# A fused two-layer attention block: maxima subtracted in the key scores' banks, and a new beginning

## The chip, the cores and the metric

The kernel runs on the 8 cores of one Trainium2 chip, one batch on each, with no traffic between the cores. The metric is the device time of the slowest core, in microseconds (us).

## What is computed

Each core has x (256 tokens by 128) and a context of the same size, and computes four residual steps:

```python
x = x + tanh(g_xattn[0]) * L0_xattn(layernorm(x), ctx)    # 16 heads of 8, block mask
x = x + tanh(g_ffn[0])   * L0_ffn(layernorm(x))           # fp6 in blocks of 32, one 128x128 weight
x = x + tanh(g_xattn[1]) * L1_xattn(layernorm(x), ctx)    # 16 heads of 8, bias and padding mask on the keys
x = x + tanh(g_ffn[1])   * L1_ffn(layernorm(x))           # 8 experts, top 2, then a layer norm
```

An attention is `softmax(q k^T * scale + mask) v`, with a projection of the output. In layer 0 image tokens attend in their own chunk of 64, text tokens to all image tokens and causally to text. The softmax subtracts each query's maximum before the exponential. Scores are made in both orders: with queries on the partitions, to find the maximum, and with keys on the partitions, for the exponential and the product with the values.

## The kernel before, in words

Every engine has its instructions in an order written out by hand, one function for each (`@block.sync`, `.tensor`, `.scalar`, `.vector`, `.gpsimd`); they meet by semaphores. In each engine instructions run in order, so a wait also holds what is written behind it.

*Beginning.* SyncE (L240 on) issues x, the constants (`cst`), the query weights of layer 0 (`q0_in`), the key weights (`k0_in`) and more, in this order. ScalarE's queue (L677) issues the context and then, once a blank is written, the mask rows four times, to partitions 0, 32, 64 and 96. TensorE warms up with matmuls on zeros (`keep_warm`, L287, counts in `WARM`), transposes context and normed x, and projects queries, keys and values (L298, L324). `hi` and `lo` are the two rounded parts of the projections.

*Stacks.* `stack_spread` (L300 on) spreads one quarter of the heads (four heads, t = 0 to 3) to 32 partitions each: a matmul with mask rows (L304: 4 rows at partition 32t), in layer 1's keys two of one row (L306, L307), then two with 32 rows (L309) that add `hi` and `lo`. ScalarE or VectorE copies the result to `stacks_sb`. In the stacks' dead rows lie the mask and a place for the maxima.

*Attention* (`attention`, on each engine; heads in groups t of four, i = 0 to 3 in row group 32i). `query_scores` (L334 on) makes a head's scores with queries on the partitions in one of four banks of QS, with two matmuls of 32 rows (L345) and in layer 0 two of 64 columns for the causal part (L350). VectorE finds the maxima (L796, L797; L799 in layer 1) and writes them to `mxp`. When all four heads of a group are done, `max_rows` (L354 on) turns them with two matmuls of 128 rows and 128 columns (L358), VectorE adds the result to the query stack (L805), and only then `key_scores` (L362 on) makes the scores with keys on the partitions (L372, causal L377), which so come out with the maximum subtracted. ScalarE takes the exponential (L634) into P, and `weigh` (L382 on) multiplies with the values (L392), 32 columns of the array for each head, all four heads of a group together. For t = 1 and 2 three warm-ups stand ahead of `max_rows`. Query scores of later groups are written between the key scores.

At the end of an attention two pairs of transposes (L401), a division on VectorE, more transposes and the projection follow; then the norms, the fp6 chain on VectorE, layer 1's key stacks, twelve warm-ups, the transposes of the normed x (L449), the query projection, and layer 1's attention. The experts stand last. ScalarE splits the experts' weights (`split_high`, L611) in quarters, three of them between layer 0's head groups, and GpSimd makes the low parts (L1051).

The functions that the change touches, and what calls them:

## Time and profile before

| | us |
|---|---|
| median of 3 runs | 119.48 (118.91 to 120.67) |
| the profiled execution | 119.71 |
| its span, slowest core (6) | 117.8 |
| spans of the 8 cores | 113.5 to 117.8 |
| granted TensorE clock, mean of core 6 | 0.786 |
| busy on core 6: PE, DVE, ACT, POOL | 98.5, 72.7, 54.7, 46.3 |

The profile is one execution on core 6, with times from the start of its span. The clock is a share of 2.4 GHz; it takes two levels, 1.00 and 0.50. A busy PE is not PE at its peak, since matmuls overlap and their ends are modelled. The chain of waits goes back from the last instruction, at each step to what released it.

### The profile page before, as it was taken

Reading aid. Unit: us, or ns where it says so; the run is one execution under the profiler, and the core shown is the slowest. Engines: PE = TensorE matmul, PEld = TensorE weight load, DVE = VectorE, ACT = ScalarE, POOL = GpSimd, SP = SyncE. Lnnn points to the kernel's source line nnn. Section 1 sums busy time; section 2 is a strip of 40 time slices with the busy share of each in tenths; the row PEclk is TensorE's granted clock in tenths of the full one; section 3 lists DMA queues with packets and bytes.
Section 4 is the critical chain, followed back from the end, with each engine's and each line's share of the span. In section 5 each row is a group of like instructions: output and inputs, shape, how many; then the busy total and the mean of one; then the engine's idle time right before and its main releaser. Section 6 shows DMA issues by size and latency. Waiting matters only on the chain.

```text
span 117.8 us, 2186 instructions; the slowest of 8 cores (113.5 to 117.8 us)
## 1 busy us (share of the span) xinstructions
PE 98.5 (84%) x768; PEld 80.8 (69%) x768; DVE 72.7 (62%) x225; ACT 54.7 (46%) x126; POOL 46.3 (39%) x68
## 2 busy tenths in 40 slices
PE   6949899999698983985599985988799999999750
PEld 6939789786565782861478454447599999999630
DVE  6634197555583796602685674214399949999862
ACT  0523343452941297422309187711279876667000
POOL 7538089986110142299940807000400013233330
PEclk9995875555557999555555599689999999999995
DMA  3995599995000000000000000000000000000001
GB/s 88 179 198 127 195 339 306 298 318 209 17 0 22 0 6 0 6 0 0 0 0 0 0 0 0 6 0 0 0 8 0 0 0 0 0 6 0 0 0 45
DMA packets 3388, 6.99 MB, mean 59 GB/s; under 512 B 785, under 2 KB 2066, under 8 KB 3250
## 3 DMA queue, kind: packets, MB, share of 16 engines
q1 hardware_dynamic: 3202, 6.67, 20.2%
q10 hardware_dynamic: 176, 0.18, 0.7%
q8 instruction: 6, 0.10, 0.3%
q14 instruction: 4, 0.03, 0.1%
HBM read 6.72 MB, written 0.13 MB: 58 GB/s over the span
## 4 chain that ended last, share of the span: by engine, by line
PE 60%; issue 14%; ACT 8%; DVE 6%; DMA 5%; POOL 3%; SPq 1%; POOLq 1%; DVEq 0%; ACTq 0%
PE QS L345 9%; PE W L392 6%; DMA wqo<-in_qo 5%; PE KS L372 3%; PE QS L464 3%; PE QS L470 3%; PE QS L467 3%; PE KS L487 3%; PE KS L287 3%; PE KS L298 3%; ACT w2h L611 2%; PE QS L358 2%; PE W L287 2%; PE KS L488 2%; PE KS L489 2%
## 5 line engine op out<-in xcount | busy, mean ns | idle before, releaser
L634 ACT ACTIVATE P<-KS 128x320 f32<-128x320 f32 (+1 forms) x30 | 13.7, 520 | 16.3 <-PE KS L372 8.2
L345 PE MATMUL QS<-stacks_sb 32*128 32x256 f32 (+1 forms) x64 | 15.0, 446 | 1.8 <-DVE mxp L799 1.0
L345 PEld LDWEIGHTS QS<-stacks_sb 32*128 32x128 f32 x64 | 10.9, 281 | 5.1 <-ACT stacks_sb L625 1.2
L956 DVE TENSOR_TENSOR stacks_sb<-P,stacks_sb 128x512 fp32r<-128x512 f32 x16 | 13.2, 822 | 0.5
L670 ACT ACTIVATE P<-QS,late 128x256 f32<-128x256 f32 x32 | 12.6, 493 | 0.0
L1051 POOL TENSOR_TENSOR w2l<-w2raw,w2h 128x1024 fp32r<-128x1024 f32 x4 | 9.4, 2351 | 7.9 <-ACT w2h L611 7.9
L372 PE MATMUL KS<-stacks_sb 32*128 32x256 f32 (+2 forms) x60 | 9.8, 419 | 3.0 <-DVE mxp L799 1.3
L392 PE MATMUL W<-P,vst 128*32 128x256 f32 (+2 forms) x128 | 11.5, 519 | 0.2 <-ACT P L634 0.2
L287 PE MATMUL QS<-zeros 128*128 128x256 f32 x53 | 10.5, 362 | 1.2 <-DVE zeros L969 1.2
L799 DVE TENSOR_REDUCE mxp<-QS 128x2 fp32r<-128x512 f32 x16 | 10.1, 685 | 2.0 <-PE QS L345 1.9
L487 PE MATMUL KS<-stacks_sb,w2h 128*128 128x256 f32 x32 | 9.7, 304 | 0.7 <-DVE stacks_sb L956 0.7
L287 PEld LDWEIGHTS QS<-zeros 128*128 128x128 f32 x53 | 9.5, 265 | 1.2 <-DVE zeros L969 1.2
L1051 POOL TENSOR_TENSOR w1l<-w1raw,w1h 128x1024 fp32r<-128x1024 f32 x4 | 9.4, 2348 | 1.3 <-ACT w1h L611 1.3
L372 PEld LDWEIGHTS KS<-stacks_sb 32*128 32x128 f32 x60 | 6.9, 274 | 4.1 <-DVE mxp L799 1.6
L464 PE MATMUL QS<-x3h,w1h 128*128 128x256 f32 x32 | 9.1, 283 | 0.0
L470 PE MATMUL QS<-x3l,w1h 128*128 128x256 f32 x32 | 9.0, 282 | 0.0
L467 PE MATMUL QS<-x3h,w1l 128*128 128x256 f32 x32 | 9.0, 281 | 0.0
L488 PE MATMUL KS<-stacks_sb,w2l 128*128 128x256 f32 x32 | 8.9, 279 | 0.0
L489 PE MATMUL KS<-stacks_sb,w2h 128*128 128x256 f32 x32 | 8.9, 279 | 0.0
L1150 POOL TENSOR_TENSOR w1raw<-w1raw 128x256 f32<-128x256 f32 x6 | 4.9, 811 | 9.9 <-DVE w1raw L965 9.8
L805 DVE TENSOR_TENSOR stacks_sb<-QS,stacks_sb 128x256 fp32r<-128x256 f32 x8 | 3.4, 425 | 8.5 <-PE QS L358 8.5
L287 PE MATMUL KS<-zeros 128*128 128x256 f32 x42 | 8.1, 343 | 0.0
(231 smaller groups left out, 235.0 us busy)
## 6 DMA issues: line engine op xcount, KB each, us to landing
w1raw<-in_w SPq DMA_DIRECT2D x4, 512.0 KB, 9.1
w2raw<-in_w SPq DMA_DIRECT2D x1, 2048.0 KB, 16.8
late<-in_late SPq DMA_DIRECT2D x1, 408.0 KB, 9.2
wkv<-in_kv SPq DMA_DIRECT2D x1, 320.0 KB, 10.6
wqo<-in_qo SPq DMA_DIRECT2D x1, 320.0 KB, 10.7
wqo<-in_qo SPq DMA_DIRECT2D x1, 256.0 KB, 6.3
wkv<-in_kv SPq DMA_DIRECT2D x1, 256.0 KB, 6.5
cin<-in_ctx ACTq DMA_DIRECT2D x1, 128.0 KB, 3.1
```

Source lines behind the costliest of these rows:

```text
L287: pe.matmul(dst, zeros[:, 0:128], zeros[:], start=start, stop=True, skip_group_check=True)
L345: last = pe.matmul(dst[:, at:at + nk], qs[l][r, t, qt * 128:qt * 128 + 128], ks[l][r, t, 0:nk], start=qt == 0, stop=True, skip_group_check ...
L372: last = pe.matmul(dst[:, b:e], ks[l][r, t, kt * 128:kt * 128 + 128], qs[l][r, t, a:z], start=kt == 0, stop=True, skip_group_check=True)
L392: last = pe.matmul(WV[t // 2][32 * i:32 * i + 32, a:z], vst[l][:, kt, NT * i + t], P[:, t % 2, i, b:e], start=(kt == 0 and t % 2 == 0), st ...
L464: pe.matmul(dst, w1h[:, w], x3h[:], start=True, stop=False)
L467: pe.matmul(dst, w1l[:, w], x3h[:], start=False, stop=False)
L470: pe.matmul(dst, w1h[:, w], x3l[:], start=False, stop=True).then_inc(s["h_ps"], 1)
L487: pe.matmul(dst, w2h[:, w], hh[:, e % 2, f], start=f == 0, stop=False)
L634: act.activation(P[:, t % 2, i, 0:cols], key_bank(n)[:, 0:cols], ACT.Exp, scale=SCALE).then_inc(s["exp_sb"], 1)
L670: act.activation(hr[:, e % 2, f], QS[:, 2 * (e % 2) + f // 2, (f % 2) * S:(f % 2) * S + S], ACT.Relu, bias=c("b1")[:, k:k + 1]).then_inc(s ...
L956: dve.tensor_tensor(hl[:, e % 2, f], hr[:, e % 2, f], hh[:, e % 2, f].bitcast(F32), ALU.subtract).then_inc(s["hl_sb"], 1)
L1051: pool.tensor_tensor(dst[:, h * n:h * n + n], src[:, h * n:h * n + n], hi[:, h * n:h * n + n].bitcast(F32), ALU.subtract).then_inc(s[signa ...
```

## The change

- *Maxima.* `max_rows` and the VectorE addition go, and with them the ring of banks and the warm-ups ahead of it. VectorE writes the maxima to `row_max`, one column for each head. `less_max` adds two matmuls of 128 rows to a head's key scores, in the bank that these have just been written to: the weights are the head's column of maxima broadcast to 128 columns, what streams is minus the unit matrix (128 and 192 columns in layer 0, 256 and 256 in layer 1). A head's key scores wait for nothing of VectorE; the subtraction waits for the head's own maximum.
- *Order.* TensorE goes by pairs of heads: two query heads, two key heads, a subtraction, half a group's weighing, a subtraction.
- *Mask rows.* One DMA brings them, to partitions 0 to 3; the rest of the tile is zero. The mask matmuls of all stacks have all 128 rows, those of layer 1's keys too.
- *Beginning.* SyncE issues x, then key weights, then query weights; ScalarE's queue issues the constants, the context and the mask rows. Keys are projected, rounded and stacked before queries. `WARM` is 24, 4, 9 where it was 22, 3, 6.
- *Splits.* ScalarE's splits of expert weights move out from between the heads: one after each attention's last copy, the others to the stretch between the attentions; GpSimd makes the first quarter itself. The selector (`wsel`) is loaded early, to columns of P that layer 0 leaves free.

```diff
-WARM = {'load': 22, 'x': 3, 'split': 6, 'rows': ({1: 3, 2: 3}, {1: 3, 2: 3}), 'weighed': 2, 'on': (3, 3), 'fp6': 20, 'lny': 12, 'lnz': 17, 'x3': 3, 'last': 2}
+WARM = {'load': 24, 'x': 4, 'split': 9, 'weighed': 2, 'on': (3, 3), 'fp6': 20, 'lny': 12, 'lnz': 17, 'x3': 3, 'last': 2}
...
-        neg_eye = sb("neg_eye", [128, 128], F32R)
+        minus_eyes = sb("minus_eyes", [128, 3 * 128], F32R)
...
-        def row(name, t, n=NSEG):
+        def row(name):
 
             a, b = ROWS_AT[name]
-            return rows[32 * t:32 * t + n, a:b]
+            return rows[:, a:b]
...
+        def query_bank(n):
+
+            return QS[:, n % 3]
 
         def key_bank(n):
 
-            return KS[:, n % 3] if n < NKEYS - 1 else ring((NT - 1, 3))
+            return (QS[:, 3], KS[:, 2], KS[:, 0], KS[:, 1])[n % 4]
+
+        def counts(l, n):
+
+            return H * l + n + 1
...
-                    ("x_in", xin[:], x), ("cst_in", cst[:], cst_in), ("q0_in", wqo[0][:, 0:NT * 128], qo0[:, 0:NT * 128]), ("k0_in", wkv[0][:, 0:NT * 128], kv0[:, 0:NT * 128]),
+                    ("x_in", xin[:], x), ("k0_in", wkv[0][:, 0:NT * 128], kv0[:, 0:NT * 128]), ("q0_in", wqo[0][:, 0:NT * 128], qo0[:, 0:NT * 128]),
                     ("v0_in", wkv[0][:, NT * 128:], kv0[:, NT * 128:]), ("bv_in", late[:, 0:128], late_in[:, 0:128]),
                     ("o0_in", wqo[0][:, NT * 128:], qo0[:, NT * 128:])):
                 sp.dma_start(dst, src).then_inc(s[name], 16)
...
-                    pe.matmul(dst, row("seg_row", t), row("seg_" + kind, t), start=True, stop=False)
+                    pe.matmul(dst, row("seg_row"), row("seg_" + kind), start=True, stop=False)
                 elif kind == "k":
-                    pe.matmul(dst, row("bias_row", t, 1), kbr[32 * t:32 * t + 1], start=True, stop=False)
-                    pe.matmul(dst, row("seg_row", t, 1), kbl[32 * t:32 * t + 1], start=False, stop=False)
+                    pe.matmul(dst, row("bias_row"), kbr, start=True, stop=False)
+                    pe.matmul(dst, row("seg_row"), kbl[:], start=False, stop=False)
...
+            def query_scores(l, n):
+
...
+                if n >= 3:
+                    pe.wait_ge(s["max_sb"], counts(l, n - 3))
+                r, dst, at = slice(32 * i, 32 * i + 32), query_bank(n), 0
...
-            def max_rows(l, t):
-
-                pe.wait_ge(s["ring_free"], 20 * l + frees((t, 3)))
-                for qt in range(2):
-                    last = pe.matmul(half(ring(("rows", t)), qt), mxp[:, qt, t], neg_eye[:], start=True, stop=True)
-                last.then_inc(s["maxrow_ps"], 1)
-
...
+            def key_scores(l, n):
+
+                t, i = n // NT, n % NT
+                if n >= 4:
+                    pe.wait_ge(s["exp_sb"], (H + 1) * l + n - 3)
+                elif l == 0:
+                    if n == 0:
+                        pe.wait_ge(s["v0_sb"], 2)
+                    else:
+                        column_ready(*(("k", 0, 2), ("k", 0, 3), ("q", 0, 3))[n - 1])
+                else:
+                    column_ready(*(("k", 1, 0), ("q", 1, 3), ("q", 1, 0), ("q", 1, 1))[n])
...
+            def less_max(l, n):
+
+                pe.wait_ge(s["max_sb"], counts(l, n))
+                dst = key_bank(n)
+                for qt in range(2):
+                    w = row_max[:, l, qt, n:n + 1].to_broadcast([128, 128])
+                    if l == 1:
+                        to = dst.rearrange("p (k q) -> p k q", k=2)[:, :, qt * 128:qt * 128 + 128]
+                        of = minus_eyes[:].rearrange("p (k q) -> p k q", k=2)[:, :, 0:128]
+                    elif qt == 0:
+                        to, of = dst[:, 0:128], minus_eyes[:, 0:128]
+                    else:
+                        to, of = dst[:, 128:320], minus_eyes[:, 128:320]
+                    last = pe.matmul(to, w, of, start=False, stop=True, skip_group_check=True)
                 last.then_inc(s["kscores_ps"], 1)
...
+            def weigh(l, t, kt):
+
+                if kt == 0:
+                    pe.wait_ge(s["exp_sb"], (H + 1) * l + NT * t + 4)
+                    if t == 0:
+                        column_ready("q", l, 2)
+                        pe.wait_ge(s[f"v{l}_sb"], 2 * (l + 1))
+                        pe.wait_ge(s["vst_set"], 4)
+                    if t == 2:
+                        pe.wait_ge(s["pvs_sb"], 2 * l + 1)
+                elif t == NT - 1:
+                    pe.wait_ge(s["exp_sb"], (H + 1) * (l + 1))
+                (a, z), (b, e) = q_range(l, kt), columns_of(l, kt)
+                for i in range(4):
+                    last = pe.matmul(WV[t // 2][32 * i:32 * i + 32, a:z], vst[l][:, kt, NT * i + t], P[:, t % 2, i, b:e],
+                                     start=(kt == 0 and t % 2 == 0), stop=(kt == 1 and t % 2 == 1), skip_group_check=True)
+                if kt == 1:
...
-            def attention(l, after):
-
-                for i in range(4):
-                    query_scores(l, 0, i)
-                after(0)
-                for i in range(3):
-                    query_scores(l, 1, i)
-                for t in range(NT):
-                    if t in (1, 2):
-                        keep_warm(WARM["rows"][l][t], WV[t // 2], start=t == 1)
-                    max_rows(l, t)
-                    if t == 0:
-                        after(1)
-                    elif t + 1 < NT:
-                        weigh(l, t - 1)
-                    if t + 1 < NT:
-                        query_scores(l, t + 1, 3)
-                    for i in range(3):
-                        key_scores(l, t, i)
-                    if t + 2 < NT:
-                        query_scores(l, t + 2, 0)
-                        query_scores(l, t + 2, 1)
-                    key_scores(l, t, 3)
-                    if t + 2 < NT:
-                        query_scores(l, t + 2, 2)
+            def attention(l, between):
+
+                for n in range(3):
+                    query_scores(l, n)
+                key_scores(l, 0)
+                between()
+                less_max(l, 0)
+                for p in range(H // 2):
+                    for n in (2 * p + 3, 2 * p + 4):
+                        if n < H:
+                            query_scores(l, n)
+                    for n in (2 * p + 1, 2 * p + 2):
+                        if n < H:
+                            key_scores(l, n)
+                    less_max(l, 2 * p + 1)
+                    if p >= 2:
+                        weigh(l, p // 2 - 1, p % 2)
+                    if p < H // 2 - 1:
+                        less_max(l, 2 * p + 2)
                 turn_weighted(l, 0)
-                weigh(l, NT - 2)
-                for pair in ((0, 1), (2, 3)):
-                    weigh(l, NT - 1, pair)
+                for kt in range(2):
+                    weigh(l, NT - 1, kt)
                 keep_warm(WARM["weighed"], KS[:, 2, 0:S])
...
-                for kind in "qk":
+                for kind in "kq":
                     pe.wait_ge(s[f"{kind}0_lo"], 1)
                     stack_spread(kind, 0, t)
             pe.wait_ge(s["tri_set"], 6)
-            pe.wait_ge(s["rounded"], 1)
-
...
+                last = columns_of(l, 1)[1]
+                for a, z in (columns_of(l, 0), columns_of(l, 1)) if n == H - 1 else ((0, last),):
+                    act.activation(P[:, t % 2, i, a:z], key_bank(n)[:, a:z], ACT.Exp, scale=SCALE).then_inc(s["exp_sb"], 1)
...
+                    if t == 3:
+                        copy(pvs[:, 0], WV[0], "weighed_ps", 4 * l + 2, "pvs_sb")
                     for i in range(4):
                         exp_head(l, t, i)
-                        if (t, i) == (2, 2):
-                            copy(pvs[:, 0], WV[0], "weighed_ps", 4 * l + 2, "pvs_sb")
-                    if l == 0 and t < 3:
-                        split_high(w1h, w1raw, t, "w1_in", "w1h_sb")
-                    elif l == 1 and t < 2:
-                        split_high(w2h, w2raw, 2 + t, "w2_in", "w2h_sb")
                 copy(pvs[:, 1], WV[1], "weighed_ps", 4 * l + 4, "pvs_sb")
+                if l == 0:
+                    split_high(w1h, w1raw, 1, "w1_in", "w1h_sb")
+                else:
+                    split_high(w2h, w2raw, 3, "w2_in", "w2h_sb")
...
+            act.dma_start(cst[:], cst_in).then_inc(s["cst_in"], 16)
             act.dma_start(cin[:], ctx_in).then_inc(s["ctx_in"], 16)
             act.wait_ge(s["rows_blank"], 1)
-            for t in range(NT):
-                act.dma_start(rows_raw[32 * t:32 * t + NSEG], rows_in).then_inc(s["rows_in"], 16)
+            act.dma_start(rows_raw[0:NSEG], rows_in).then_inc(s["rows_in"], 16)
...
+            def maximum(l, n):
+
+                dve.wait_ge(s["qscores_ps"], counts(l, n))
+                src = query_bank(n)
                 if l == 0:
-                    n = n_keys(0, 0)
-                    dve.tensor_reduce(mxp[:, 0, t, to:to + 1], src[:, 0:n], AX, ALU.max)
-                    last = dve.tensor_reduce(mxp[:, 1, t, to:to + 1], src[:, n:n + S], AX, ALU.max)
+                    k = n_keys(0, 0)
+                    dve.tensor_reduce(row_max[:, 0, 0, n:n + 1], src[:, 0:k], AX, ALU.max)
+                    last = dve.tensor_reduce(row_max[:, 0, 1, n:n + 1], src[:, k:k + S], AX, ALU.max)
                 else:
-                    last = dve.tensor_reduce(mxp[:, :, t, to], src.rearrange("p (q k) -> p q k", q=2), AX, ALU.max)
...
+                for n in range(H):
+                    maximum(l, n)
...
+            pool.wait_ge(s["rows_in"], 16)
+            pool.tensor_copy(rows[:], rows_raw[:]).then_inc(s["rows_sb"], 1)
+            for a, w in ((0, 128), (128, 64), (192, 128)):
+                pool.tensor_scalar(minus_eyes[:, a:a + w], ident[:, 0:w], -1.0, None, ALU.mult).then_inc(s["rounded"], 1)
             pool.tensor_tensor(two_ones[:], eye_r[:, ROW_BIAS:ROW_BIAS + 1], eye_r[:, ROW_SEG:ROW_SEG + 1], ALU.add).then_inc(s["two_ones_sb"], 1)
...
+            n = E * FB * 128 // 4
+            pool.wait_ge(s["w1_in0"], 16)
+            pool.tensor_copy(w1h[:, 0:n], w1raw[:, 0:n]).then_inc(s["first_w1h_sb"], 1)
+            low_part(w1l, w1raw, w1h, 0, "first_w1h_sb", 1, "w1l_sb")
```

The order of the matmuls on TensorE, in layer 0's attention. Before, around the maxima's rows of group 2 (L287 are warm-ups, L358 the rows, L392 the weighing, L345 and L350 query scores, L372 key scores):

```order
L345 MATMUL QS<-stacks_sb 128x128
L345 MATMUL QS<-stacks_sb 128x256
L350 MATMUL QS<-causal,eye 128x64 x2
L287 MATMUL W<-zeros 128x256 x3
L358 MATMUL QS<-neg_eye,mxp 128x128 x2
L392 MATMUL W<-P,vst 32x192 x4
L392 MATMUL W<-P,vst 32x128 x4
L345 MATMUL QS<-stacks_sb 128x128
L345 MATMUL QS<-stacks_sb 128x256
L350 MATMUL QS<-causal,eye 128x64 x2
L372 MATMUL KS<-stacks_sb 128x192
```

Now, in the third pair (L375 is the subtraction, L354 and L359 are key scores, L330 query scores):

```order
L354 MATMUL KS<-stacks_sb 128x192
L354 MATMUL KS<-stacks_sb 128x128
L359 MATMUL KS<-eye,causal 128x64 x2
L375 MATMUL KS<-minus_eyes,row_max 128x128
L375 MATMUL KS<-minus_eyes,row_max 128x192
L392 MATMUL W<-P,vst 32x192 x4
L375 MATMUL KS<-minus_eyes,row_max 128x128
L375 MATMUL KS<-minus_eyes,row_max 128x192
L330 MATMUL QS<-stacks_sb 128x128
L330 MATMUL QS<-stacks_sb 128x256
```

What moved: the whole array is used in one place for four heads before, and in two places for each pair of heads now, with half a weighing between them.

The same engine, from the last stacks of layer 0 on. Before:

```order
L304 MATMUL KS<-rows 128x256
L309 MATMUL KS<-w2l,spread_to 128x256 x2
L345 MATMUL QS<-stacks_sb 128x128
L345 MATMUL QS<-stacks_sb 128x256
L350 MATMUL QS<-causal,eye 128x64 x2
L345 MATMUL QS<-stacks_sb 128x128
L345 MATMUL QS<-stacks_sb 128x256
L350 MATMUL QS<-causal,eye 128x64 x2
L345 MATMUL QS<-stacks_sb 128x128
L345 MATMUL QS<-stacks_sb 128x256
L350 MATMUL QS<-causal,eye 128x64 x2
L358 MATMUL QS<-neg_eye,mxp 128x128 x2
```

Now (L294 is the mask matmul, L299 the 32-row ones):

```order
L359 MATMUL QS<-eye,causal 128x64 x2
L294 MATMUL W<-rows 128x256
L299 MATMUL W<-w2l,spread_to 128x256 x2
L294 MATMUL KS<-rows 128x256
L299 MATMUL KS<-w2l,spread_to 128x256 x2
L294 MATMUL KS<-rows 128x256
L299 MATMUL KS<-w2l,spread_to 128x256 x2
L294 MATMUL KS<-rows 128x256
L299 MATMUL KS<-w2l,spread_to 128x256 x2
L375 MATMUL QS<-minus_eyes,row_max 128x128
L375 MATMUL QS<-minus_eyes,row_max 128x192
L330 MATMUL QS<-stacks_sb 128x128
```

What moved: the first key head is scored before the last four stacks (the row L359 on top), and the first subtraction stands right behind them.

## Rows read from the trace of the kernel before

**Rows 1.** Stretches: length, busy time of engines, clock (PEclk), DMA share, GB/s

```profile
21.00:26.00 5.00, 4.98 (x56) 3.91 (x54) 2.73 (x9) 2.52 (x6) 5.00 (x6) 0.50 0.97 299
47.00:52.00 5.00, 5.00 (x33) 4.18 (x32) 2.08 (x9) 1.57 (x4) 2.44 (x3) 0.50 0.01 3
56.00:78.00 22.00, 18.83 (x145) 12.38 (x146) 12.37 (x24) 11.51 (x22) 8.93 (x4) 0.66 0.00 1
68.00:72.00 4.00, 2.95 (x35) 1.96 (x35) 2.91 (x5) 3.30 (x6) 1.51 (x1) 1.00 0.00 0
```

**Rows 2.** Chain that ended last, layer 0's attention: start, length (us), what

```profile
17.59 0.62 PE QS L358 x2
...
21.09 0.94 PE W L287 x3
22.03 0.32 PE QS L358 x2
22.35 1.23 PE W L392 x16
23.58 0.40 PE QS L345
...
24.47 0.29 DVE mxp L796
...
26.05 0.94 PE W L287 x3
...
35.97 0.73 PE KS L287 x2
```

**Rows 3.** Groups of instructions, shapes apart, of VectorE and ScalarE

```profile
L799 DVE TENSOR_REDUCE mxp<-QS 128x2 fp32r<-128x512 f32 x16 | 10.1, 685 | 2.0 <-PE QS L345 1.9
...
L634 ACT ACTIVATE P<-KS 128x512 f32<-128x512 f32 x15 | 8.0, 602 | 8.2 <-PE KS L372 8.2
```

**Rows 4.** Layer 1's attention, in the chain (first two) and the timeline of PE

```profile
56.26 0.93 PE QS L345 x8
...
64.68 1.86 PE W L392 x16
...
69.46 1.07 PE L392 MATMUL W<-P,vst 128*32 128x256 f32 x16 [0.15 <-ACT P L634]
70.47 0.39 PE L372 MATMUL KS<-stacks_sb 32*128 32x256 f32 x3
...
77.83 0.50 PE L287 MATMUL KS<-zeros 128*128 128x256 f32 x2
```

**Rows 5.** The beginning: timeline of weight copies (VectorE), then the chain

```profile
7.94 0.75 DVE L767 COPY natural_q<-wqo 128x128 f32<-128x128 f32 x1 [1.89 <-DMA wqo<-in_qo]
...
12.53 0.45 PE W L304
...
13.66 0.48 ACT stacks_sb L625
...
14.28 0.51 PE QS L345 x7
```

**Rows 6.** Timeline of PE, values of layer 1: L324 whole array, L326 one row

```profile
39.84 0.48 PE L326 MATMUL QS<-r,x3T 1*128 1x128 f32 x2
...
40.67 0.48 PE L326 MATMUL QS<-r,x3T 1*128 1x128 f32 x2
```

**Rows 7.** Timeline, layer 1's key stacks (L306 first) to the transposes (L449)

```profile
47.49 0.58 PE L306 MATMUL QS<-x3l,rows 1*128 1x256 f32 x1
...
48.68 2.93 PE L287 MATMUL KS<-zeros 128*128 128x256 f32 x12
49.58 0.60 DVE L749 TENSOR_SCALAR xn_lny<-x,mv_lny,rstd_lny 128x128 f32<-128x128 f32 x2 [0.82 <-POOL rstd_lny L1037]
51.40 0.63 PE L449 MATMUL W<-cst,xn_lny 128*128 128x128 f32 x2
```

**Rows 8.** Timeline of ScalarE at the end of layer 0's attention

```profile
38.10 0.38 ACT L611 ACTIVATE onT<-QS 128x256 f32<-128x256 f32 x1 [1.65 <-PE QS L440]
```

147 lines of the change are left out of this document (39 added, 108 removed).

## The prediction

> **What bounds the kernel now.** I read the page, then the stretches by clock, then the chain that ended last, then single places. In both attentions TensorE carries the chain, and through most of them at half its clock. In the stretches [rows 1] PE is busy 4.98 of 5.00 us in layer 0, with a granted clock of 0.50, that is 1.2 GHz; in 68:72, in layer 1, it is 1.00, 2.4 GHz. Layer 0's attention does not come out of the low clock although PE hardly rests. What it does there are mostly 32-row matmuls, which use a quarter of the array; the stretch at 68 us at the high clock follows a weighing of 1.86 us [rows 4].
>
> The chain [rows 2] shows the turn for four heads: the warm-ups start at 21.09 and again at 26.05 us, 4.96 us. Of that, warm-up and maxima's rows take 0.94 + 0.32, weighing 1.23, and the other 2.47 us are 32-row matmuls. From 23.58 us four heads in four different row groups go through side by side, and VectorE has the last of them at 24.47: 0.87 us for all four, less the handover. A visit of the whole array between 32-row matmuls is dear beside that: two matmuls of 128 columns take 0.62 us when they stand alone (17.59), and 0.32 us when the array is in that mode already (22.03). So about 0.3 us of each visit is the change there and back.
>
> VectorE and ScalarE have room. A head's maxima take 0.69 us in layer 1, over 512 columns, and layer 0's have 384; an exponential takes 0.60 us [rows 3]. For 16 heads that is at most 11 us of a stage of over 20.
>
> **The change, part by part.** Sums are made against the profiled execution, 119.71 us (span 117.8 us), which is 0.2 us over the median of 119.48.
>
> *The beginning.* Key weights are issued where the query weights were, and the constants go to ScalarE's queue, so both weights are issued one SyncE issue (0.4 us) earlier; the copy of the query weights started at 7.94 us, on its DMA [rows 5]. I take 0.5 us off. Of the removed issues, three were row copies, off the path. Three more warm-ups (0.21 us each at the low clock) stand in front of the stacks but take the place of waiting for the low parts; I count them at nothing (0.6 us if that cover is gone).
>
> *The mask rows with 128 rows.* This looks like a saving of three small DMAs and is the first large cost. Before, the mask matmuls of a stack sit in the stack's own row group, so stacks overlap: four take from 12.53 us to 13.66, when ScalarE copies [rows 5]. Now each stack is whole array, then 32 rows, then whole array again. The trace has this pattern once, at the high clock: two whole-array passes and two one-row passes alternate every 0.83 us (39.84 to 40.67, [rows 6]). A layer-0 stack has one pass fewer, and I take 0.1 off for its columns alone: 0.73 us; at the low clock between 1.2 (only the columns and half the gaps grow) and 1.46 (all doubles), I take 1.3. Layer 0: first stack at 12.5 us as before, four stacks 2.9, three query heads and one key head 0.6 (0.51 for four query heads' first matmuls at 14.28, [rows 5]), four more stacks 5.2 at the low clock, then head 0's subtraction 0.62: 21.8 us.
>
> *The maxima subtracted in the bank.* Removed: four row visits with their wait for VectorE's addition, and two warm-ups of three matmuls. Added: 32 whole-array matmuls per layer, in 14 visits where there were 4. In layer 0 a pair of heads costs 0.87 (two query and two key heads in four row groups) + 0.62 + 0.32 = 1.8 us while nothing is weighed (two pairs, 3.6), and 0.87 + 0.62 + half a weighing 0.61 + 0.62, with 0.05 for the 64 more columns, = 2.75 us after that (five pairs, 13.8). Four heads so take 5.5 us against 4.96. The last pair, the transposes and the last weighing: 0.87 + 0.62 + 0.61 + 0.62 + 1.23 = 3.95. The weighing ends at 21.8 + 3.6 + 13.8 + 3.95 = 43.1 us; before, it ended at 35.97 [rows 2]. That is +7.1. With the 0.5 of the beginning and 1.1 for the part of the second stacks that still runs at the high clock: **+5.5 us** (bounds +8, and -5 if the clock stays high).
>
> *Layer 1's key stacks.* Four stacks ran side by side from 47.49 to the first warm-up at 48.68 us, 1.2 us; twelve warm-ups follow, and the transposes at 51.40 stand behind them, though their input was written by 50.18 [rows 7]. Each stack now alternates two whole-array and two 32-row matmuls: 0.83 us at the high clock, 1.45 to 1.66 at the low one. Four: 3.3 or about 6.0. The twelve warm-ups still follow, so nothing covers it: +4.8 at the low clock, +1.0 at the high. The stretch 47:52 is low [rows 1]: I take **+4.3**.
>
> *Layer 1's attention.* Before: 56.26 to 77.83 us, 21.6 us; the mean clock of 0.66 in 56:78 means that 0.16 / 0.5 of 22 us, 7.0 us, were at the high clock [rows 1]. After, all at the low clock: opening 2.4 (0.93 for four heads at 56.26, a reduction 0.69, a visit 0.73), two pairs of 1.95, five of 0.80 + 0.73 + 0.90 + 0.73 = 3.15 (visits of 256 columns a matmul 0.11 dearer; weighing 1.86 for four heads, [rows 4]), end 4.8: 26.9, +5.3. At the high clock a pair takes about 1.85 (weighing 1.07 for four heads, a group of four heads 0.4 [rows 4]), so that 7.0 us there do what takes 11.9 at the low one, 4.9 us back: +0.4. I take nearer to the latter, **+1.5** (bounds +5.3 and -5.6).
>
> *The rest.* ScalarE no longer splits weights between heads; two splits now stand between the last copy of an attention and the transposed output, about 1 us in a gap that is now 1.65 us (the idle time in the row of [rows 8]): nothing, and 1 each if the gap closes. GpSimd's last low part starts after layer 1's attention and should end just ahead of the root that the next norm wants: nothing, and up to 1 if late. Its copy of the first quarter lies beside the fp6 chain. A key bank is free again after the exponential of the head four back; at 0.6 us each ScalarE is ahead of pairs of 2 to 3 us.
>
> Sum: 119.7 + 5.5 + 4.3 + 1.5 = 131.0, less 0.2 for the median: **130.8 us**.
>
> The alternation of [rows 6] prices a mask matmul by what stands round it. The Trainium skill (TensorE: Matmul & The Clock Gate, "Why this matters for your kernels") says that a matmul with 32 rows takes as long as one with 128 and the gain of few rows is only that tiles run together. If 128 rows merely ended the overlap of the stacks, they would cost some 4 us fewer than I count, and the sum would be near 127.
>
> **Rivals.** *The clock stays high.* Twice in each pair the whole array works now, and that may keep TensorE at 2.4 GHz through both attentions. Against it: stacks and four-head groups are the work in which the clock fell before, and it stayed low through all of layer 0 although warm-ups stood in it. Price, by figures a little over half of those at the low clock, since gaps don't halve: eight stacks 5.8 and what is between them 0.9, pairs of 1.15 and 1.6, end 2.1, so layer 0 ends near 31 us (-5); key stacks +1; layer 1 16 us (-5.6). That is 110 us, the other side, and it is decided by whether the clock at the first pairs is 1.00. The Trainium skill (TensorE: Matmul & The Clock Gate, "Why this matters for your kernels") says to keep TensorE busy without gaps for full throughput; by that rule this rival would hold, as PE will hardly idle. The stretches of [rows 1] disagree with the rule as it stands: PE 4.98 of 5.00 us busy, and the clock at 0.50.
>
> *The changes of mode cost little.* Then visits cost their columns alone: 40 visits by 0.3 are 12 us, and the time is 119, no change. For it: TensorE loads weights beside matmuls where it can, and recorded starts are not array time. Against it: the 0.62 against 0.32 us of the same two matmuls [rows 2], and the 0.83 of [rows 6].
>
> *Layer 1 recovers early.* Its pairs are denser, and before it came back after one weighing. If it does by the third pair: -5, so 126.
>
> *Nothing recovers.* Both layers and the key stacks wholly low, second stacks too: 135 to 136.
>
> **How the numbers follow.** My forecast (128 to 134) 0.45, layer 1 early (123 to 128) 0.2, all low 0.1, no change 0.1, high clock 0.15. Low end: leaving out the high clock and a little more, 117.5; high end 136.5. A difference under 2% cannot be told from none here. Faster by over 2%: 0.15; within 2%: 0.1; slower: 0.75.
>
> **What would show it.** In the profile after: a granted clock of 0.5 from the second stacks to the end of layer 0's weighing; pairs of 2.7 us between subtractions; that weighing ending 5 to 7 us later; layer 1's key stacks over 5 us long, with PE going from whole-array to 32-row matmuls in each; DVE waiting for query scores. Wrong: a clock of 1.0 at the first subtraction, pairs of 1.6 us, or stacks that overlap as before.

## The result, and the profile after

The changed kernel takes 137.24 us (median of 10 runs, 134.61 to 138.97), the kernel before 119.47 beside it (10 runs, 117.70 to 121.75). The ratio is 1.145, 95% interval 1.133 to 1.158. Forecast were 130.8 us and 117.5 to 136.5: the right direction, by the mechanism named, but 17.8 us slower where 11.3 were forecast, and outside the range. Medians here and below hold all runs of a kernel and ratios leave the disturbed ones out, so the two can differ a little. The profiled execution took 136.46 us, with a span of 134.6 on its slowest core, 7. Rows of the changed kernel are of this core.

The page: busy time of engines, the clock in 40 slices, the chain by engine and line, and the largest new group.

```profile
PE 122.2 (91%) x810; PEld 93.3 (69%) x810; DVE 69.6 (52%) x216; ACT 56.1 (42%) x127; POOL 48.0 (36%) x71
...
PEclk9999955555555555555865555555899999999997
...
PE 79%; DMA 5%; issue 5%; DVE 3%; POOL 3%; ACT 2%; POOLq 1%; ACTq 0%; DVEq 0%
...
L375 PE MATMUL KS<-minus_eyes,row_max 128*128 128x256 f32 (+2 forms) x48 | 17.8, 480 | 0.0
```

PE is busy 122.2 us where it was 98.5; the other engines are within 3.1 us of what they were. In the clock's row 21 of the 28 slices up to the experts read 5, the low clock; the first five read 9. The stretches answer to [rows 1]: layer 0's attention, the way from it to the FFN's matmuls, layer 1's key stacks, and layer 1's attention.

```profile
22.00:27.00 5.00, 5.00 (x55) 3.47 (x54) 2.32 (x9) 1.76 (x5) 2.38 (x5) 0.50 0.97 325
...
38.00:54.00 16.00, 14.97 (x74) 11.29 (x74) 10.17 (x46) 7.15 (x16) 5.39 (x7) 0.50 0.01 2
54.00:64.00 10.00, 9.97 (x34) 7.78 (x34) 2.08 (x9) 4.24 (x7) 6.79 (x5) 0.50 0.00 0
...
68.00:94.00 26.00, 25.46 (x156) 14.09 (x154) 10.93 (x19) 10.02 (x19) 4.51 (x2) 0.50 0.00 1
```

The last row is the surprise. Before, the mean clock was 0.66 in this attention [rows 1]; now it is 0.50 in all 26 us, with PE busy 25.46 of 26.00, and on the other cores too but for the first 2 us at most.

The chain in layer 0, over one pair of heads and a little more, beside the turn for four heads of [rows 2]: subtraction (L375), weighing (L392), subtraction, scores.

```profile
26.11 0.67 PE KS L375 x2
26.79 0.59 PE W L392 x8
27.37 0.67 PE QS L375 x2
28.05 0.42 PE QS L330 x2
28.54 0.15 PE QS L330
28.78 0.13 PE QS L335 x4
28.91 0.67 PE KS L375 x2
29.59 0.80 PE W L392 x8
```

A pair takes 28.91 - 26.11 = 2.80 us (forecast 2.75), four heads 5.6 where they took 4.96. In layer 1, by the timeline of PE:

```profile
80.40 0.80 PE L375 MATMUL KS<-minus_eyes,row_max 128*128 128x256 f32 x2
81.13 1.08 PE L392 MATMUL W<-P,vst 128*32 128x256 f32 x8
82.14 0.80 PE L375 MATMUL KS<-minus_eyes,row_max 128*128 128x256 f32 x2
...
83.61 0.80 PE L375 MATMUL KS<-minus_eyes,row_max 128*128 128x256 f32 x2
```

That is 3.21 us a pair, by the price given for 1.2 GHz (3.15). Layer 1's key stacks, beside [rows 7]: each passes from whole-array matmuls (L296, L297) to 32-row ones (L299) and back.

```profile
54.86 0.56 PE L296 MATMUL QS<-x3l,rows 128*128 128x256 f32 x1
55.22 0.41 PE L297 MATMUL QS<-kbl,rows 128*128 128x256 f32 x1
55.56 0.79 PE L299 MATMUL QS<-w2l,spread_to 32*128 32x256 f32 x2
56.28 0.58 PE L296 MATMUL W<-x3l,rows 128*128 128x256 f32 x1
...
60.62 2.93 PE L277 MATMUL KS<-zeros 128*128 128x256 f32 x12
63.35 0.63 PE L442 MATMUL W<-cst,xn_lny 128*128 128x128 f32 x2
```

From 54.86, where the first begins, to 60.62 they take 5.8 us where they took 1.2.

Where the 16.8 us between the slowest cores' spans (117.8 and 134.6) come from, by the first or last start of a kind of matmul on PE:

| | before | after | difference | forecast |
|---|---|---|---|---|
| span's start to layer 0's last weighing | 35.6 | 40.3 | +4.7 | +5.5 |
| to the FFN's matmuls | 11.1 | 13.7 | +2.65 | 0 |
| to the transposes of the normed x | 4.8 | 9.3 | +4.6 | +4.3 |
| to layer 1's first query scores | 4.9 | 4.1 | -0.8 | 0 |
| to layer 1's last weighing | 21.1 | 26.2 | +5.1 | +1.5 |
| to the end | 40.3 | 40.9 | +0.6 | 0 |

Two slowest cores need not be alike, so the medians of the eight cores stand beside this: layer 0's last weighing ends the first part at 33.4 and 40.3 us (+6.9), the way to the FFN's matmuls is 11.2 and 13.2 (+2.0), that to the transposes 4.5 and 6.8 (+2.3), and layer 1's attention 21.1 and 26.3 (+5.2). The spans are 115.7 and 131.1.

### The profile page after: what moved, and what is told of

Its sections match the earlier page's. It is cut to its first block, busy times and chain, and to the rows that moved or that the text cites. A ratio compares the mean times of both kernels' runs of the same rounds, so it can differ in the third digit from the quotient of the medians.

```text
span 134.6 us, 2236 instructions; the slowest of 8 cores (128.8 to 134.6 us)
## 1 busy us (share of the span) xinstructions
PE 122.2 (91%) x810; PEld 93.3 (69%) x810; DVE 69.6 (52%) x216; ACT 56.1 (42%) x127; POOL 48.0 (36%) x71
## 3 DMA queue, kind: packets, MB, share of 16 engines
q1 hardware_dynamic: 3170, 6.55, 17.8%
## 4 chain that ended last, share of the span: by engine, by line
PE 79%; DMA 5%; issue 5%; DVE 3%; POOL 3%; ACT 2%; POOLq 1%; ACTq 0%; DVEq 0%
PE KS L375 12%; PE W L392 10%; PE QS L330 7%; PE KS L277 6%; DMA cin<-in_ctx 5%; PE QS L375 4%; PE KS L299 3%; PE QS L458 3%; PE QS L464 3%; PE KS L481 3%; PE QS L461 3%; PE KS L483 2%; PE KS L482 2%; PE KS L288 2%; POOL w2l L1026 2%
## 5 line engine op out<-in xcount | busy, mean ns | idle before, releaser
L624 ACT ACTIVATE P<-KS 128x320 f32<-128x320 f32 (+4 forms) x26 | 12.4, 491 | 22.0 <-PE KS L375 22.0
L375 PE MATMUL KS<-minus_eyes,row_max 128*128 128x256 f32 (+2 forms) x48 | 17.8, 480 | 0.0
L375 PEld LDWEIGHTS KS<-minus_eyes,row_max 128*128 128x128 f32 x48 | 11.9, 313 | 6.7 <-issue 3.2
L790 DVE TENSOR_REDUCE row_max<-QS 128x2 fp32r<-128x512 f32 x16 | 10.3, 688 | 9.9 <-PE QS L330 9.9
L392 PE MATMUL W<-P,vst 128*32 128x256 f32 (+2 forms) x128 | 14.3, 555 | 0.0
L932 DVE TENSOR_TENSOR stacks_sb<-P,stacks_sb 128x512 fp32r<-128x512 f32 x16 | 13.1, 822 | 0.6
L330 PE MATMUL QS<-stacks_sb 32*128 32x256 f32 (+1 forms) x64 | 12.5, 461 | 0.5 <-DVE stacks_sb L778 0.5
L354 PE MATMUL KS<-stacks_sb 32*128 32x256 f32 (+2 forms) x48 | 11.9, 467 | 0.0
L787 DVE TENSOR_REDUCE row_max<-QS 128x1 fp32r<-128x128 f32 x16 | 4.6, 286 | 13.2 <-PE QS L335 13.2
L277 PE MATMUL KS<-zeros 128*128 128x256 f32 x42 | 10.8, 429 | 0.0
L330 PEld LDWEIGHTS QS<-stacks_sb 32*128 32x128 f32 x64 | 8.0, 284 | 3.5 <-issue 2.5
L277 PEld LDWEIGHTS KS<-zeros 128*128 128x128 f32 x42 | 9.4, 323 | 1.4 <-issue 1.4
## 6 DMA issues: line engine op xcount, KB each, us to landing
w1raw<-in_w SPq DMA_DIRECT2D x4, 512.0 KB, 10.5
```

What stands on the lines that cost most here:

```text
L277: pe.matmul(dst, zeros[:, 0:128], zeros[:], start=start, stop=True, skip_group_check=True)
L330: last = pe.matmul(dst[:, at:at + nk], qs[l][r, t, qt * 128:qt * 128 + 128], ks[l][r, t, 0:nk], start=qt == 0, stop=True, skip_group_check ...
L375: last = pe.matmul(to, w, of, start=False, stop=True, skip_group_check=True)
L392: last = pe.matmul(WV[t // 2][32 * i:32 * i + 32, a:z], vst[l][:, kt, NT * i + t], P[:, t % 2, i, b:e], start=(kt == 0 and t % 2 == 0), st ...
L624: act.activation(P[:, t % 2, i, a:z], key_bank(n)[:, a:z], ACT.Exp, scale=SCALE).then_inc(s["exp_sb"], 1)
L932: dve.tensor_tensor(hl[:, e % 2, f], hr[:, e % 2, f], hh[:, e % 2, f].bitcast(F32), ALU.subtract).then_inc(s["hl_sb"], 1)
```

## The experiments

A theory of the changes of mode (one between whole-array and 32-row matmuls costs time wherever it stands) stood against prices for columns, for waits, and for the clock alone. Each time is the median of a kernel's runs, with that of the kernel before, run beside it. Spans, stretches and clocks of cores are those of the profiled execution of each kernel.

### The parts, each alone

`u_masks`: the mask matmuls back in 32-row groups.

```diff
-                    pe.matmul(dst, row("seg_row"), row("seg_" + kind), start=True, stop=False)
+                    pe.matmul(dst, row("seg_row", t), row("seg_" + kind, t), start=True, stop=False)
...
-            act.dma_start(rows_raw[0:NSEG], rows_in).then_inc(s["rows_in"], 16)
+            for t in range(NT):
+                act.dma_start(rows_raw[32 * t:32 * t + NSEG], rows_in).then_inc(s["rows_in"], 16)
```

> The changed kernel with the mask matmuls of the stacks back in 32-row groups (four copies of the mask rows); the maxima are still subtracted by 128-row matmuls. Theory 1 (a change between whole-array and 32-row matmuls costs 0.3 us and more at 1.2 GHz, wherever it stands): 8 visits of the whole array leave layer 0's stacks and 4 leave layer 1's, which the prediction priced at 4.3 us in layer 0 and 4.3 in layer 1: 137 less 8 is 129 us, and 4 us shorter between the FFN's matmuls and the transposes of lny (9.3 to about 5). Theory 2 (the new maxima alone make it slow, by the waits on VectorE's maxima): 136 to 137. Theory 3 (the clock decides: more whole-array work helps it): 137 or more, as whole-array work is taken away.

Measured: 126.78 us beside 119.44, 10.5 less than the changed kernel where 8 were expected. Layer 0's last weighing comes 4.1 us earlier in the median of the cores. From the FFN's matmuls to the transposes it is 3.3 to 5.0 us on the cores, as before. Layer 1's attention stays at 26.2 to 26.5 us.

`b_masks`: the opposite edit in the kernel before (128-row mask matmuls and one copy of the rows, nothing else).

> The kernel before with nothing of the change but the 128-row mask matmuls of the stacks and the one copy of the mask rows. Theory 1 (change of mode costs): the undoing of this part took 10.5 us off the changed kernel, so 6 to 11 us on top of the kernel before, 126 to 130, of it about 4 between the FFN's matmuls and the transposes of lny. Theory 2 (this part costs only in the company of the new maxima, as the clock is already lower there): 1 to 4 us.

Measured: 127.28 beside 120.09, +7.2. FFN to transposes takes 8.2 to 9.3 us, layer 0's attention 22.6 to 24.0 (20.7 to 21.3 before), layer 1's 20.7 to 21.2 (20.9 to 22.9 before). So this part costs by itself, and layer 1's attention does not suffer from it. All the rest of the change (the maxima, the new beginning, the moved splits) costs 7.3 (`u_masks` less its kernel before); the two make 14.5, and the whole change 17.8. The 3.3 us between them are not shown to be a cost of the two together: by the medians of the eight cores' spans it is 7.4 and 6.6 of 15.4, which leaves 1.3.

`begin`: the new beginning alone, with everything else as before; key projection, rounding and stacks go ahead of those of the queries as well.

```diff
-                    ("x_in", xin[:], x), ("cst_in", cst[:], cst_in), ("q0_in", ...
+                    ("x_in", xin[:], x), ("k0_in", ...
...
+            act.dma_start(cst[:], cst_in).then_inc(s["cst_in"], 16)
...
```

> The kernel before with nothing of the change but its beginning: key weights second in the queue, the constants from ScalarE's queue, key projection, key halves and key stacks ahead of those of the queries; four copies of the mask rows and the old maxima stay. In the changed kernel the first stack's matmul began 1.45 us earlier than in the kernel before (11.0 against 12.5 us). If that shift passes through: 1 to 1.5 us less than before, 118 to 118.5. Rival (query stacks and the clock's fall meet it later): no difference, 119.5 to 120.

Measured: 119.68 (6 runs, 118.63 to 120.86) beside 120.40 (11 runs). No difference can be told. The shift of 1.45 us came from comparing the slowest cores of two kernels: in the median of the eight cores the first stack's matmul starts at 10.5 us in the kernel before, 10.4 in the changed one and 10.7 in `begin`.

### The price of a change of mode

`visit128` and `visit32`: one matmul of 4 columns and zeros more ahead of 24 heads' key scores, in the kernel before. The two differ only in its rows.

```diff
                 r, dst = slice(32 * i, 32 * i + 32), key_bank(n)
+                if i > 0:
+                    pe.matmul(dst[:, 0:4], zeros[:, 0:128], zeros[:, 0:4], start=True, stop=True, skip_group_check=True)
```

> The kernel before with one more matmul of 4 columns (zeros, overwritten by the scores behind it) on all 128 rows of the array ahead of the key scores of heads 1, 2 and 3 of each column: 24 visits of the whole array between 32-row matmuls, with 96 columns in all. Theory 1 (the change itself costs): the row of before gave 0.62 us for two matmuls behind a change where 0.32 is usual, and a visit holds two changes: 24 times 0.3 to 0.5 us is +7 to +12 us, so 127 to 131. Theory 2 (columns and instructions cost): 24 times about 0.05 us, +1.2, so 121, the same as its control with 32 rows.

> The control of the run with 24 visits: the same 24 matmuls of 4 columns at the same places, on the 32 rows of the head's own row group, so that the array's mode never changes. Both theories: 24 times about 0.05 us, +1.2 us, so 120 to 121; what the kernel with 128 rows takes beyond this is the price of the change of mode alone.

Measured: 138.93 and 121.44 beside 119.44, where 127 to 131 and 120 to 121 were expected. On 32 rows 96 columns of zeros cost 2.0 us (which includes the kernels' spread), and on the whole array 17.5 more (15 between the medians of the eight cores' spans, 132.3 and 117.4). The recorded length of the small matmul tells none of it (visit128, then visit32):

```profile
L371 PE MATMUL KS<-zeros x22: 373/374/374, 19.7 to 90.5; 128*128 128x4 f32 x22
```

```profile
L371 PE MATMUL KS<-zeros x22: 238/367/369, 17.0 to 75.2; 32*128 32x4 f32 x22
```

It shows in when the next ones start: layer 0's attention takes 28.8 to 29.5 us with the whole-array visits and 21.6 to 22.4 with the others, both at 1.2 GHz for nearly all of it. That is about 7 us for 12 visits, 0.57 us each. In layer 1 the 12 cost 0.8 each, and the clock has its part there. This is the stretch of layer 1's attention on core 1 of visit128 and on core 0 of visit32:

```profile
60.10:91.10 31.00, 29.51 (x156) 19.98 (x156) 12.35 (x23) 12.51 (x22) 10.13 (x5) 0.50 0.00 1
```

```profile
55.70:76.90 21.20, 18.54 (x156) 12.64 (x156) 12.12 (x23) 11.26 (x21) 9.33 (x5) 0.68 0.00 1
```

What the two runs do not separate is why: a visit of the whole array both changes the mode and ends the overlap of the row groups on either side of it, and the price holds both.

`pairs`: the changed kernel with a pair's two subtractions in one place.

```diff
                     less_max(l, 2 * p + 1)
+                    if p < H // 2 - 1:
+                        less_max(l, 2 * p + 2)
                     if p >= 2:
                         weigh(l, p // 2 - 1, p % 2)
-                    if p < H // 2 - 1:
-                        less_max(l, 2 * p + 2)
```

> The changed kernel with both subtractions of a pair of heads in one place, so that 14 of the 32 subtractions stand right behind another one instead of behind the weighing or the next scores. Nothing is computed less. Theory 1 (the change of the array's mode costs): in each of the pairs 2 to 6 of a layer one of four changes goes (less_max, weigh, less_max becomes less_max, less_max, weigh), 10 in all, at 0.3 us each: 3 us less, 134 us. Theory 2 (the columns that the subtractions stream cost): the same columns, so 137. Theory 3 (PE waits for the maxima or the exps): the first weighing and the exps of the pair's second head come at other times, and 137 to 139, with more idle time of PE in the pairs.

Measured: 130.15 beside 119.44, 7.1 less than the changed kernel where 3 were expected, with the same matmuls (8.4 less by the medians of the eight cores' spans, 131.1 and 122.7). A pair of layer 1 at 1.2 GHz, by the timeline of PE:

```profile
69.60 0.58 PE L330 MATMUL QS<-stacks_sb 32*128 32x256 f32 x2
...
70.34 1.22 PE L375 MATMUL KS<-minus_eyes,row_max 128*128 128x256 f32 x4
71.49 1.08 PE L392 MATMUL W<-P,vst 128*32 128x256 f32 x8
72.51 0.58 PE L330 MATMUL QS<-stacks_sb 32*128 32x256 f32 x2
```

2.91 us, 0.30 less than 3.21: the price expected. What goes is one change of four in a pair, that between the weighing (128 rows, 32 columns of the array) and a subtraction; a turn from and to 32-row matmuls stays. Ten such changes are 3 us. The other 4 us are the clock, which comes back within layer 1's attention. Its start and its second half on core 0:

```profile
64.00:74.00 10.00, 9.64 (x65) 6.75 (x63) 6.42 (x11) 4.14 (x8) 4.11 (x2) 0.50 0.01 2
...
78.00:84.50 6.50, 6.50 (x73) 3.45 (x69) 2.60 (x6) 3.26 (x8) 0.00 (x0) 0.99 0.00 0
```

It comes back at 73 to 79 us on every core, and that attention takes 18.0 to 22.7 us instead of 26.2. Here taking away a visit works twice: by its own price, and by bringing the clock back.

`masks_pairs`: `u_masks` and `pairs` together.

> Both edits in the changed kernel: mask rows in 32-row groups, and both subtractions of a pair in one place. If the prices of the changes of mode simply add up: 137.2 less 10.5 less 7.1 is 119.6, as the kernel before. If each edit had won the same stretch of high clock: 122 to 125.

Measured: 119.87 beside 120.09; ratio 1.013 (1.003 to 1.022). The two edits add up and give back nearly all the loss, but this isn't faster than the kernel before. This kernel still has the new beginning and the moved splits, so these do not account for the loss.

### The clock in layer 1's attention

`burst`: 24 fillers (matmuls of zeros) in the changed kernel, where PE waits ahead of the query stacks.

```diff
             project_natural("q", 1, xnT[1])
+            keep_warm(24, QS[:, 2, 0:S])
             pe.wait_ge(s["v1_sb"], 4)
```

> The changed kernel with 24 filler matmuls of 128 rows and 256 columns behind layer 1's query projection, where PE waits for VectorE (about 64.7 to 69 us of the trace), so that the whole array is busy until the query stacks begin. It tests the term that the prediction missed, layer 1's attention at 1.2 GHz throughout. Theory A (whole-array work brings the clock up, and once up the attention keeps it): pairs at 1.6 to 1.9 instead of 3.15 us, 8 us less or more, 125 to 130. Theory B (it comes up, and falls back behind the first pairs, whatever came before, since 32-row work doesn't hold it): 0 to 3 us less, 134 to 137, with one or two pairs at the high clock. Theory C (the clock of the attention has nothing to do with the work ahead of it): 137 to 139, the fillers' own time added.

Measured: 138.78 beside 120.09. The slowest core gains nothing, but the cores part. Spans and clocks of two cores in one execution, then their stretches of layer 1's attention, core 0 and core 6:

```profile
core 0: 119.7 us, clock 0.853
...
core 6: 136.7 us, clock 0.725
```

```profile
63.00:79.30 16.30, 15.75 (x159) 9.70 (x162) 10.67 (x19) 10.53 (x21) 7.36 (x4) 1.00 0.00 1
```

```profile
70.30:96.20 25.90, 25.35 (x158) 14.43 (x162) 10.84 (x19) 10.52 (x21) 3.51 (x2) 0.54 0.01 1
```

The same instructions take 16.3 us and 25.9. On core 0 the clock is 1.00 throughout; on the others it fell 1.5 to 3 us in, and on six of them came back only when that attention ended (core 5 won it back at 74 us and ended at 125.3). A pair on core 0 takes 1.87 us (71.64 - 69.77), as the prediction had it for the high clock (1.85):

```profile
69.77 0.50 PE L375 MATMUL KS<-minus_eyes,row_max 128*128 128x256 f32 x2
...
71.64 0.51 PE L375 MATMUL KS<-minus_eyes,row_max 128*128 128x256 f32 x2
```

So theory A is true of the first core, B of most. The time of the slowest core is that of theory C, with the fillers' own time added.

`before_burst` and `mp_burst`: the same 24 fillers in the kernel before and in masks_pairs.

> The kernel before with nothing but the 24 fillers behind layer 1's query projection. Theory A2 (each kernel keeps 2.4 GHz through layer 1's attention once it enters it so): 16 to 18 instead of 21 us from the first query scores to the last weighing, 3 us less, 116 to 117. Theory B2 (the old attention has too little whole-array work to keep it): the clock is lost within the first column, 20 to 21 us there, and 120 to 121.

> The kernel with mask rows in row groups and both subtractions of a pair in one place (119.9 us), and the 24 fillers behind layer 1's query projection. Without them its clock came back by itself 12 to 15 us into layer 1's attention, which took 19.0 to 20.2 us; with the changed kernel's own attention only 1 core of 8 kept the clock from the start (16.3 us). Theory (fewer changes of mode make the same whole-array work denser, so the clock is kept): all cores at 16 to 17 us, 2 us less, 117.5 to 118.5. Rival (it falls all the same): 120 to 122.

Measured: 123.60 beside 120.79 (116 to 117, or 120 to 121, was expected), and 120.33, with a ratio of 1.008 (1.004 to 1.012), in the range given for the rival. The kernel before lost the clock on all 8 cores within some 5 us of its attention. Core 7, in three stretches:

```profile
59.70:64.00 4.30, 2.94 (x21) 1.94 (x24) 3.71 (x7) 0.72 (x2) 1.31 (x1) 1.00 0.00 0
64.00:74.00 10.00, 9.56 (x72) 6.22 (x70) 6.39 (x12) 6.19 (x10) 3.31 (x2) 0.51 0.01 2
74.00:81.50 7.50, 6.18 (x62) 3.25 (x54) 2.01 (x6) 4.42 (x9) 1.40 (x1) 0.74 0.00 0
```

That is theory B2, and its fillers cost 2.8 us. In mp_burst five of eight cores kept the clock (15.3 to 15.4 us), three lost it (17.7 to 19.4); the time is that of the slowest.

These runs also give the price of a visit at 2.4 GHz. On core 1 of mp_burst, at that clock, a pair takes 68.06 - 66.38 = 1.68 us, where core 0 of burst took 1.87 with one change more:

```profile
66.38 0.73 PE L375 MATMUL KS<-minus_eyes,row_max 128*128 128x256 f32 x4
...
68.06 0.50 PE L375 MATMUL KS<-minus_eyes,row_max 128*128 128x256 f32 x2
```

That is 0.19 us, beside 0.30 at 1.2 GHz, and the whole attentions agree (15.3 and 16.3 us, five changes apart).

### The missed stretch ahead of the FFN

In the changed kernel xd was ready at 51.0 us (50.7 and 0.34), and its transposes (L282) started at 52.8, behind 20 fillers at 1.2 GHz:

```profile
L880 DVE SCALAR_TENSOR_TENSOR xd<-yq,eighth,pq x2: 337/338/338, 50.5 to 50.7; 128x128 f32<-128x128 f32 x2
...
L282 PE MATMUL KS<-cst,xd x2: 415/418/421, 52.8 to 53.0; 128*128 128x128 f32 x2
```

This delay goes with the low clock and not with the kernel. Cores 1, 3, 4 and 7 of the changed kernel have it, 1.7 us each, and take 13.7 us from the last weighing to the FFN's matmuls; cores 0, 5 and 6, with the clock back by 44 us, have none and take 11.4 to 11.5. Core 0 of the kernel before had it too (1.7 us, and 13.8), with a clock of 0.50 there.

`fewer_fp6`: 12 of these fillers instead of 20.

```diff
-WARM = {... 'fp6': 20, ...}
+WARM = {... 'fp6': 12, ...}
```

> The changed kernel with 12 instead of 20 filler matmuls ahead of the transposes of xd. In the changed kernel's slowest core xd was done at 51.0 us and its transposes began at 52.7, behind 20 fillers of 0.213 us at 1.2 GHz. Theory 1 (the fillers stand in the way where the clock is at 1.2 GHz): 8 times 0.213 = 1.7 us less, 135.5, and 1.7 us less from the last weighing of layer 0 to the FFN's matmuls (13.7 to 12.0). Rival (the fillers bring the clock back, so that fewer of them cost as much behind): 137 to 139.

Measured: 137.43 beside 120.09, ratio 1.158 (1.146 to 1.170): nothing gained. The transposes now follow xd at once (it is written at 51.8 to 52.1 on core 0, and they start at 52.2), and this stretch takes 12.6 us on six cores instead of 13.7 on four. But from the FFN to the transposes it takes 8.0 to 9.3 on every core, where four had stood at 5.4 to 5.5. The row of core 0, its slowest, with the key stacks in it:

```profile
54.00:64.00 10.00, 9.89 (x34) 7.69 (x34) 2.08 (x9) 4.18 (x8) 6.89 (x5) 0.50 0.01 2
```

On those four cores of the changed kernel (1 to 4) the clock was at 1.00 from 52 to 55 us on for some 10 us. Here no core has more than 3.4 us of it at a time between 50 us and the end of layer 1's attention, and core 0 has none. With the fewer fillers the stacks lose at least what the stretch ahead of them gains (the two together take 19.4 us in the median of the changed kernel's cores, 21.1 here): the rival was right.

### Versions that try to hold the clock

`pairs_hold4`, `hold4`, `hold8`: fillers added in the visit of the subtractions, where they add no change of mode; hold4 and hold8 are masks_pairs with 4 and 8 of them, with 8 ahead of layer 0's first subtraction and burst's 24, pairs_hold4 is pairs with 4 alone.

```diff
                     less_max(l, 2 * p + 1)
                     if p < H // 2 - 1:
+                        fill(l, 2 * p + 1, 4)
                         less_max(l, 2 * p + 2)
...
```

> The changed kernel with both subtractions of a pair in one place (130.2 us) and 4 fillers in each pair, 64 in all, without the bursts ahead of the attentions and with the 128-row mask matmuls. Theory 2 (streamed columns are what the new maxima cost): 64 x 0.213 = 13.6 us more, 143 to 144, on every core. Theory H (the clock is kept if it is high at the start, and isn't won back if it is not): cores differ by up to 10 us, and the slowest comes to 135 to 144; any core that enters layer 1's attention at 2.4 GHz stays there through it.

> The kernel with both edits (mask rows in row groups, both subtractions of a pair in one place), and whole-array fillers: 4 matmuls of zeros (256 columns, added to a key bank) at each pair's subtractions, 64 in all, 8 ahead of layer 0's first subtraction and 24 behind layer 1's query projection. No change of mode is added. Theory H (32-row work lets the clock fall and whole-array work holds it; in the run with 24 fillers one core kept 2.4 GHz through layer 1's attention and ended at 119.7 where others took 136): layer 1's 8 pairs at 2.1 instead of 3.1 us, 8 us less, and layer 0's up to 5 less: 105 to 113. Rival (fillers are only columns): 64 x 0.21 at 1.2 GHz + 8 x 0.21 + 24 x 0.1 = 17 us more, 137.

> The same with 8 fillers in each pair instead of 4. Theory H: as 4 where those hold the clock, and 64 x 0.107 = 7 us more; where 4 don't hold it on every core, this does, and the slowest core comes to 112 to 118. Rival (only columns): 31 us more than without, 150.

Measured: pairs_hold4 137.75, hold4 130.19 and hold8 131.92, beside 120.40. The columns' price is there: pairs_hold4 is 7.6 above pairs, nearly all of it in layer 0 at the low clock. Its cores end alike (131.2 to 133.6 us), where up to 10 us between them had been expected. In hold4 four cores had the clock through the stacks and to 35 to 38 us; four had lost it at 13 to 15 us, in the stacks. Spans of cores of both kinds:

```profile
core 3: 127.8 us, clock 0.838
core 4: 126.5 us, clock 0.837
core 5: 126.3 us, clock 0.837
core 6: 114.7 us, clock 0.955
```

Layer 0's attention took 18.8 us on the first four, 31.7 to 32.2 on the others. All expectations for hold4 and hold8 were missed: the slowest core counts, and even the best in this execution ended at 114.7, as its way to the FFN's matmuls had grown to 13.4 us. In hold8 the mean clock of the cores is 0.90 to 0.96, above any of the kernel before, and the spans are 121.3 to 130.2: its fillers cost more than the clock gives back.

`fast_a`, `fast_b`: masks_pairs with the 24 fillers of burst, with fillers behind layer 0's first stacks too and ahead of its first subtraction (6 each in fast_a, 8 in fast_b), and in the pairs.

```diff
                 for kind in "kq":
                     pe.wait_ge(s[f"{kind}0_lo"], 1)
                     stack_spread(kind, 0, t)
+                fill(QS[:, 2], 6, True)
...
                     if p < H // 2 - 1:
+                        fill(key_bank(2 * p + 2), 4 if l == 0 else 0)
                         less_max(l, 2 * p + 2)
```

> The same with whole-array fillers in layer 0 as well: 6 behind each of the first two pairs of stacks, 6 ahead of the first subtraction, 4 in each pair of layer 0 alone. In the run with 4 fillers in each pair, four cores stayed at 2.4 GHz from 5 to 36 us, took 18.8 us over layer 0's attention (32 us on the four that had lost it at 14 us) and ended at 114.6 to 116.9. If the added fillers hold it through the stacks on every core: layer 0's attention at 19 to 20 instead of 22 to 24 us, less 1.5 us for the fillers, 114.5 to 117. If one core still loses it in the stacks: 127 to 130.

> The same with 8 fillers instead of 6 ahead of the attention, 3 instead of 4 in each pair of layer 0, and 2 in each pair of layer 1. If held throughout: 115 to 118, layer 1's attention about 17.5 to 18 us; if a core loses it in layer 0: 126 to 130.

Measured: fast_a 126.87 (118.27 to 128.72), two of its cores in the profiled execution at 123 to 124 and six at 111 to 115; fast_b 121.30 (117.20 to 121.76), beside 120.79. In fast_b all cores of the profiled execution held the clock through layer 0's attention (17.5 us where it was 21.3), and six of them, core 3 among these, through layer 1's too:

```profile
15.00:33.00 18.00, 18.00 (x270) 14.48 (x270) 11.34 (x44) 8.55 (x22) 9.55 (x18) 1.00 0.83 258
56.60:73.30 16.70, 16.15 (x172) 10.81 (x176) 10.72 (x19) 10.07 (x21) 9.36 (x5) 1.00 0.00 1
```

But the fillers start layer 0's query scores at 14.8 us in the median, where it was 12.2, and from the last weighing to the FFN's matmuls it takes 13.7 to 15.0 us, where it was 11.2: the 4 us are gone again. In that second stretch PE waits 2.2 us for VectorE (core 2).

`fast_c`, `fast_d`: fast_b with 22 fillers ahead of the transposes that follow layer 0's last weighing, 'fp6' 14 in fast_c and 20 in fast_d, and in fast_d more fillers behind the stacks and in the pairs.

```diff
-WARM = {... 'on': (3, 3), 'fp6': 20, ...}
+WARM = {... 'on': (22, 3), 'fp6': 14, ...}
```

> The last version with 3 fillers in each pair of layer 0 and 2 in layer 1's, and now 22 instead of 3 fillers behind layer 0's last weighing, where PE waited 2.2 us for VectorE's on and lost the clock at 36 us, and 14 instead of 20 ahead of xd's transposes, which began 1.3 us behind xd there (fillers at 1.2 GHz). If the clock holds to the FFN: 13.7 to 15 us from the last weighing to the FFN's matmuls become 12.5 to 13.5, so 1 to 2 us less than fast_b's fast runs (117.2, 118.3): 115.5 to 117.5. If not: the fillers stand in the way, 118 to 121.

> The same with more fillers where fast_b lost the clock on single cores: 10 instead of 8 behind each pair of stacks, 4 in each pair of layer 0 and 3 in each of layer 1, and 20 ahead of xd's transposes. If these losses are what made fast_b's slower executions (121.4, one core at 119.6): no core above 118, 117 to 118.5 in nearly all executions, about 1 us above the best of fast_b. If not: 120 to 122 again.

Measured: 119.68 beside 120.13, ratio 1.012 (1.001 to 1.023), and 122.38, ratio 1.036 (1.024 to 1.049), above both of its expectations. The first brought that stretch to 12.8 to 13.1 us, but on seven of eight cores layer 1's attention now took 19.5 us or more. In fast_d one core had 2.4 GHz from 7 us to its end, and a span of 112.9; the slowest took 120.2. No version beats the kernel before in its median.

## Why the prediction missed

**What was right.** Visits of the whole array between 32-row matmuls are the cost, in both layers and in the key stacks. The price of 0.3 us came out in pairs at 0.30, though what pairs takes away is the change between weighing and subtraction, and the 0.3 was read from visits between 32-row matmuls; a visit of its own between 32-row matmuls costs more, 0.57, probably since it also ends their overlap; no run separates the two. The Trainium skill (TensorEngine Tiling (Array Packing), "Key Properties") says that changing the tiling mode drains TensorE; the 0.57 us for 4 columns fit that, but don't show a drain by themselves. The pairs (2.80 and 3.21 us for 2.75 and 3.15) were sized well, and so were the key stacks on the slowest core (+4.6 for +4.3). That all cores would be low there was not so: cores 1 to 4 had the high clock, and their way from the FFN's matmuls to the transposes is 5.4 to 5.5 us for 4.5 before (median), near the +1.0 given for it. (How +1.0 follows is not told: four stacks of 0.83 less 1.2 are +2.1, and what the twelve warm-ups give back at that clock has no term.) Layer 0 was forecast at +5.5: the slowest cores give +4.7, and the medians, 33.4 and 40.3, give +6.9. The 0.5 us taken off for the beginning can't be told from nothing in `begin`.

**The step that failed: layer 1's attention, +1.5 by the prediction and +5.1 measured.** Its two ends were priced, and the lower clock's +5.3 came true; the error was "I take nearer to the latter", which carried 7 us at the high clock over from the kernel before. No row stood behind that choice, only the argument that denser pairs bring the clock back as early. No core of the changed kernel had the high clock there between its first 2 us and its last weighing. The runs show that it isn't the work ahead: u_masks changes much of that and keeps 26.2 us or more, and b_masks has the new stacks ahead of the old attention and keeps its 21. It is this attention's own order: joining two visits in five pairs of a layer (pairs) brings the clock back on every core, and from a high start the changed order keeps it on one core of eight, the order with fewer changes on five. But the number of changes alone is not the rule: by the order of matmuls on PE the modes change 12 times in layer 1's attention in the kernel before, 30 in the changed one and 25 in pairs, and the kernel before lost the clock from the same start on all eight cores and had it back for some 3 us only. How the chip weighs such work wasn't measured.

**The second: "The rest", counted at nothing, +2.65 ahead of the FFN.** The cover named there was ScalarE's. What lay on the path of the slowest core was PE's own row of 20 fillers, hidden on core 6 before, and 1.7 us late at 1.2 GHz: a fixed count of fillers takes longer when the clock is low. Yet taking 8 of them away gained nothing (fewer_fp6): on four cores they buy the clock of the stacks behind them.

**The rivals.** The outcome was the one called "nothing recovers" (135 to 136, chance 0.1), with the 2.65 us on top. Its chance was too low, since what it asks for is only that the state that layer 0 was seen in holds in layer 1 as well. The high end, 136.5, had no term for the fillers. "The changes cost little" fell with visit128. "Layer 1 recovers early" did not happen; it is what pairs brings about, where this attention is 6.9 us shorter in the median of the cores (19.4), 1.5 of it by the price of five changes; the rival was priced at 5. "The clock stays high" was off for this kernel, but its prices were good: 16 us for layer 1's attention, 16.3 on core 0 of burst.

The Trainium skill (TensorE: Matmul & The Clock Gate, "Why this matters for your kernels") asks for a TensorE kept busy without gaps. The traces disagree where the work is 32-row matmuls between changes of mode: busy 25.46 of 26.00 us with the clock at 0.50.

**Left open.** Which cores lose the clock in an execution, and why one of two cores with the same program does, was not settled. The change of mode was not told from the loss of overlap.

## What to carry over

Count the changes between whole-array and 32-row matmuls in a loop before anything else, and put all whole-array work of an iteration in one place: a change taken away saved 0.2 to 0.3 us here, and a visit of 4 columns between 32-row matmuls cost 0.57. Where TensorE has two clocks, price each stage at both, and carry a stretch at the high clock over to a changed loop only if a row shows that the loop's own work brings it back. On eight cores the slowest one sets the time, so a remedy that helps six of eight gains nothing.

## What the runs showed that I had not expected

- One program, one execution: layer 1's attention takes 16.3 us on one core and 25.9 on another, and their spans are 119.7 and 136.7.
- Matmuls that compute nothing can pay for themselves: with 8 fillers fewer their stretch is 1.1 us shorter, and the kernel is not.
- In fast_b (core 2) a VectorE multiplication of 128 columns took 2.47 us, where two of the same line take 0.62 later on. The timelines of VectorE and GpSimd, and the later two in the chain:

```profile
31.90 2.47 DVE L876 TENSOR_TENSOR yq<-yq,ib 128x128 f32<-128x128 f32 x1
```

```profile
31.87 2.36 POOL L1036 TENSOR_TENSOR w1l<-w1raw,w1h 128x1024 fp32r<-128x1024 f32 x1
```

```profile
41.23 0.62 DVE yq L876 x2
```

It started 0.03 us behind GpSimd's subtraction and ended 0.14 us after it. PE's next transposes waited behind this for 2.2 us, which is part of what a faster layer 0 ran into. The Trainium skill (SBUF — State Buffer, "SBUF: two separate sides") says that VectorE, with two inputs in SBUF, and GpSimd take one shared port in turn, each for a whole instruction; the rows agree.
